# Groups of 384 nodes in columns in place of groups of 512 nodes in rows, in a three-layer graph network on one core

**Profile.** How to read it: one execution, slowest core, us unless ns; L and a number is a source line. 1 busy time by engine, 2 the same in 40 slices (tenths; PEclk the granted TensorE clock), 3 DMA queues, 4 the chain that set the end, 5 groups by cost and what they waited for, 6 DMA issues and landing times. The chain is left out here.

```text
span 3099.3 us, 68899 instructions
## 1 busy us (share of the span) xinstructions
PE 3004.1 (97%) x16291; PEld 2505.8 (81%) x16291; DVE 2411.4 (78%) x7005; ACT 1524.1 (49%) x3730; POOL 1671.1 (54%) x2172
## 2 busy tenths in 40 slices
PE   8999999999799999999979999999997999999998
PEld 6888888888688888888868888888886777777776
DVE  7777777777678888888868888888885877777777
ACT  3333333333244444444434444444444888888878
POOL 2333333333365555555545555555545777777775
PEclk9999999999999999999989999999998999999999
DMA  4445444454467777777757776777775676666665
GB/s 166 189 187 192 189 191 188 189 196 188 159 208 252 247 251 245 249 247 247 249 176 251 246 254 241 252 243 252 246 245 185 247 251 239 249 246 243 248 221 216
DMA packets 228455, 695.84 MB, mean 225 GB/s; under 512 B 56520, under 2 KB 59129, under 8 KB 228432
## 3 DMA queue, kind: packets, MB, share of 16 engines
q1 hardware_dynamic: 171984, 618.40, 55.0%
q0 software_dynamic: 56448, 77.18, 8.2%
HBM read 412.98 MB, written 359.48 MB: 249 GB/s over the span
## 5 line engine op out<-in xcount | busy, mean ns | idle before, releaser
L664 POOL DMA_INDIRECT gath<-t_tab,idx x1176 | 1195.9, 1017 | 541.2 <-issue 280.5
L246 PE MATMUL ps<-w_hi,hT_hi 128*128 128x512 f32 (+1 forms) x3136 | 1246.2, 397 | 0.3 <-DVE hT_lo L377 0.3
L246 PE MATMUL ps<-w_lo,hT_hi 128*128 128x512 f32 (+1 forms) x3136 | 1152.7, 368 | 0.0
L246 PE MATMUL ps<-w_hi,hT_lo 128*128 128x512 f32 (+1 forms) x3136 | 1150.8, 367 | 0.0
L246 PEld LDWEIGHTS ps<-w_hi,hT_hi 128*128 128x128 f32 x3136 | 593.4, 189 | 120.7 <-issue 1.1
L246 PEld LDWEIGHTS ps<-w_hi,hT_lo 128*128 128x128 f32 x3136 | 592.1, 189 | 107.5
L246 PEld LDWEIGHTS ps<-w_lo,hT_hi 128*128 128x128 f32 x3136 | 596.2, 190 | 72.3
L848 ACT ACTIVATE t_out<-ps 128x512 f32<-128x512 f32 x392 | 234.5, 598 | 823.9 <-PE ps L246 823.9
L364 POOL TENSOR_TENSOR t_out<-t_raw,bias 128x256 f32<-128x256 f32 x392 | 287.4, 733 | 541.9 <-ACT t_raw L342 541.9
L719 DVE SCALAR_TENSOR_TENSOR v_buf<-ps,inv_deg,in_buf 128x256 f32<-128x256 f32 x1176 | 520.3, 479 | 54.3 <-PE ps L784 35.7
L867 DVE TENSOR_TENSOR p_out<-ps,bias_p 128x512 f32<-128x512 f32 x392 | 271.2, 692 | 261.5 <-ACT t_out L848 261.4
(11 more groups left out here) (117 smaller groups left out, 3494.4 us busy)
## 6 DMA issues: line engine op xcount, KB each, us to landing
p_tab<-p_out SPq DMA_DIRECT2D x294, 512.0 KB, 4.3
t_tab<-t_out SPq DMA_DIRECT2D x294, 512.0 KB, 3.1
in_buf<-p_tab SPq DMA_DIRECT2D x294, 512.0 KB, 5.3
in_buf<-in_x SPq DMA_DIRECT2D x97, 512.0 KB, 3.2
x_buf<-in_x SPq DMA_DIRECT2D x97, 512.0 KB, 3.3
out<-p_out SPq DMA_DIRECT2D x97, 512.0 KB, 3.4
gath<-t_tab,idx POOLq DMA_INDIRECT x1176, 3.1
w_f<-in_L_gnn_W_self SPq DMA_DIRECT2D x3, 256.0 KB, 3.7
```

The source lines that it names most:

```text
L246: last = nc.tensor.matmul(out_ap, h[:, slot, tile, c, :], w[layer][:, c, :], start=start and n == 0, stop=n == 3 * C - 1)
L664: nc.gpsimd.indirect_dma_start(out=m.gath[:, 4 * h + n, :], out_offset=None, in_=m.t_tab[self.layer - 1][:, :], in_offset=bass.IndirectOff ...
```

**Starting point.**

| engine | busy us (share of the span) | instructions |
|---|---|---|
| PE (matmul) | 3004.1 (97%) | 16291 |
| DVE | 2411.4 (78%) | 7005 |
| POOL | 1671.1 (54%) | 2172 |
| ACT | 1524.1 (49%) | 3730 |

**Reference program.**

```python
edge_index = jnp.stack([src, dst])
dst, src = edge_index[0], edge_index[1]          # inside the network
h = x @ W_in + b_in
deg = jnp.maximum(segment_sum(1, dst), 1.0)[:, None]
for l in range(3):
    agg = segment_sum(h[src], dst) / deg
    h = relu(agg @ W_agg[l] + h @ W_self[l] + b_hid[l])
return layernorm(x + (h @ W_out + b_out))        # no scale, no shift
```

**Change tried.**

- Groups are of 384 nodes (131 groups of 3 tiles, one step per group). Edge buckets are of 192 nodes (262 of them, two per group), still with 128 slots each.
- The self product is computed with the weights stationary and 384 nodes moving, so P is stored transposed, features on partitions. The message product keeps nodes on partitions and now moves 256 columns.
- The sum of the gathered rows is computed with the gathered rows stationary and the one-hot matrix moving (256 columns, split in two parts, in the middle passes; 192 columns in float32 in the last), so the sum comes out transposed. The transposes of `v_buf` are gone; `v_buf` = sum + P is one operation of 768 elements. The division by the degree is put in the split of the gathered rows (middle) or the one-hot (last).
- Degrees are no longer counted with a matmul in the first pass; the first middle pass gets them by comparing slot tables.
- The last pass has the bias in fp32r instead of bf16, gathers two times per group instead of three, makes the one-hots on DVE alone, and has a new order of steps on ACT and DVE.
- The blocks between the passes are gone. If any bucket has more than 128 edges, a general path behind the last pass recomputes everything (5 phases over 391 tiles and 3 over the edges, one tile after another).

The diff, cut to its core:

```diff
-TPG = 4
+TPG = 3
 GROUP = P * TPG
+HALVES = 2
+SPAN = GROUP // HALVES
+COLS = C * GROUP
+WINDOW = 256
...
-def split_products(nc, m, out_ap, slot, tile, layer, start=True):
...
+def messages_product(nc, m, q, layer, bank, w0, bias=False):
+    lasts = []
+    for j in range(TPG):
+        out = m.ps[:, bank + j // 2, (j % 2) * D:(j % 2) * D + D]
+        if bias:
+            nc.tensor.matmul(out, m.ones_r[0:3, :], m.bo_3[0:3, :], start=True, stop=False)
+        n = 0
+        for c in range(C):
+            for h, w in ((m.hT_hi, m.w_hi), (m.hT_hi, m.w_lo), (m.hT_lo, m.w_hi)):
+                last = nc.tensor.matmul(out, h[:, q, c, j * P:(j + 1) * P], w[layer][:, c, w0:w0 + D],
+                                        start=n == 0 and not bias, stop=n == 3 * C - 1)
+                n += 1
...
+def self_product(nc, m, q, layer, bank):
+    for f in range(C):
+        out = m.ps[:, bank + f, 0:GROUP]
+        n = 0
+        for c in range(C):
+            for h, w in ((m.hT_hi, m.w_hi), (m.hT_lo, m.w_hi), (m.hT_hi, m.w_lo)):
+                last = nc.tensor.matmul(out, w[layer][:, c, f * P:(f + 1) * P], h[:, q, c, :],
+                                        start=n == 0, stop=n == 3 * C - 1)
+                n += 1
...
+    def make_v(self, dve, place, bank):
+        m, g, n, q = self.m, place.g, place.n, place.q
+        wait(dve, self.p_in[q], 16 * n + 16)
+        wait(dve, self.summed, g + 1)
+        self.nc.vector.tensor_tensor(
+            m.v_buf[:, q, :].rearrange("p (c n) -> p c n", c=C), m.ps[:, bank:bank + C, 0:GROUP],
+            m.in_buf[:, q, :].rearrange("p (c n) -> p c n", c=C), ALU.add).then_inc(self.v_done, 1)
...
 def last_pass(nc, m):
...
         @block.scalar
...
             def step(i, j):
-                g.split_hi(act, i, j)
-                mean_and_root(i, j)
-                normalise(i, j)
...
+            def mean_and_root(i, r):
+                if place := at(i, r, -1):
+                    g, s = place.g, place.q4
+                    wait(act, y_done, g + 1)
...
+            def step(i, r):
+                normalise(i, r)
+                mean_and_root(i, r)
+                if place := at(i, r, 1):
+                    a.split_hi(act, place, multiplied, signals=2)
...
         @block.vector
...
             def step(i, j):
-                invert, times_ve, times_rstd, factor, improve, shift = scales(i, j)
-                invert()
-                g.make_pick_odd(dve, i, j)
-                times_ve()
-                g.make_v(dve, i, j, between=times_rstd)
-                factor()
-                improve()
-                g.split_lo(dve, i, j)
-                shift()
-                residual(i, j)
...
+            def step(i, r):
+                make_pick(i, r)
+                scales(i, r)
+                residual(i, r)
+                if place := at(i, r, 1):
+                    a.make_v(dve, place, V)
+                    a.split_lo(dve, place)
...
         @block.tensor
...
+            def sum_per_node(i, r):
+                if place := at(i, r, 1):
+                    g, s = place.g, place.q4
+                    a.wait_gathered(pe, place)
+                    wait(pe, a.picked, g + 1)
+                    wait(pe, a.v_done, g)
+                    for h in range(HALVES):
+                        for c in range(C):
+                            last = nc.tensor.matmul(m.ps[:, V + c, h * SPAN:(h + 1) * SPAN],
+                                                    m.gath[:, HALVES * s + h, c * P:(c + 1) * P],
+                                                    m.pick_f[:, s % 2, h, :], start=True, stop=True)
+                    last.then_inc(a.summed, 1)
...
-        for layer in (1, 2):
-            add_overfull_buckets(nc, m, layer - 1)
-            middle_pass(nc, m, layer)
-        add_overfull_buckets(nc, m, LAYERS - 1)
-        last_pass(nc, m)
+        for layer in (1, 2):
+            middle_pass(nc, m, layer)
+        last_pass(nc, m)
+        general_path(nc, m)
```

More of the change, by code:

```diff
@@ L53, in wait, with __init__ @@
     engine.wait_ge(sem, count)
[L56 to L65, removed]
[L67 to L72 removed]
+class Place:
+    def __init__(self, g, n, q, n4, q4):
+        self.g, self.n, self.q, self.n4, self.q4 = g, n, q, n4, q4
@@ new lines, with __init__, at, run @@
+class Steps:
+    def __init__(self, unroll, groups):
+        self.unroll, self.groups = unroll, groups
+    def at(self, i, r, ahead):
+        o = r + ahead
+        g = self.unroll * i + o
+        if isinstance(g, int) and not 0 <= g < self.groups:
+            return None
+        u = self.unroll
+        return Place(g, (u // 2) * i + o // 2, o % 2, (i + o // 4) if u == 4 else None, o % 4)
+    def run(self, engine, step, lead=0, flush=0, loop=True):
+        u = self.unroll
+        first = -(-lead // u)
+        for i in range(-first, 0):
+            for r in range(u):
+                if u * i + r >= -lead:
+                    step(i, r)
+        end = (self.groups - 5) // u
+        for i in range(2):
+            for r in range(u):
+                step(i, r)
+        with engine.Fori(2, end) as i:
+            for r in range(u):
+                step(i, r)
+        for g in range(u * end, self.groups + flush):
+            step(g // u, g % u)
@@ new lines, in rows_of, with columns_of, rest_parts, load_rows @@
+def rows_of(table, g):
+    return table[bass.ds(g * GROUP, GROUP), :].rearrange("(p j) d -> p (j d)", j=TPG)
+def columns_of(table, g):
+    return table[bass.ds(g * P, P), :]
+def rest_parts(m):
+    first = (m.NG - 1) * GROUP
+    full, rest = divmod(m.N - first, TPG)
+    parts = []
+    if full:
+        parts.append((0, full, first, TPG))
+    if rest:
+        parts.append((full, full + 1, first + full * TPG, rest))
+    return parts
+def load_rows(m, sp, table, buf, q, g, sem):
+    if isinstance(g, int) and g == m.NG - 1:
+        for a, b, row, j in rest_parts(m):
+            sp.dma_start(buf[a:b, q, 0:j * D],
+                         table[row:row + (b - a) * j, :].rearrange("(p j) d -> p (j d)", j=j)).then_inc(sem, 16)
+    else:
+        sp.dma_start(buf[:, q, :], rows_of(table, g)).then_inc(sem, 16)
@@ new lines, in row_loads, with store_rows @@
+def row_loads(m, place):
+    extra = 16 * (len(rest_parts(m)) - 1) if isinstance(place.g, int) and place.g == m.NG - 1 else 0
+    return 16 * place.n + 16 + extra
+def store_rows(m, sp, table, buf, q, g, sem):
+    if isinstance(g, int) and g == m.NG - 1:
+        for a, b, row, j in rest_parts(m):
+            sp.dma_start(table[row:row + (b - a) * j, :].rearrange("(p j) d -> p (j d)", j=j),
+                         buf[a:b, q, 0:j * D]).then_inc(sem, 16)
+    else:
+        sp.dma_start(rows_of(table, g), buf[:, q, :]).then_inc(sem, 16)
@@ new lines, in messages_product @@
+def messages_product(nc, m, q, layer, bank, w0, bias=False):
[10 more added lines that the diff above has]
+                n += 1
+        if j > 0:
+            lasts.append(last)
+    return lasts
@@ L299, in first_pass_and_buckets, with column @@
         block = ctx.enter_context(nc.Block())
+        def column(i, e):
+            k = 3 * i + e
+            if isinstance(k, int) and not 0 <= k < EK:
+                return None
+            return k, e % 3
         @block.sync
         def _(sp):
[L303 to L312, removed]
+            def step(i, r):
+                if place := at(i, r, 1):
+                    g, q = place.g, place.q
+                    wait(sp, transposed, g + 1)
+                    if isinstance(g, int) and g + 2 >= m.NG:
                         wait(sp, stored[q], 32)
@@ L328, in _ @@
+            steps.run(sp, step, lead=1)
             for q in range(2):
-                sp.wait_ge(stored[q], 32 * NI)
+                sp.wait_ge(stored[q], 32 * ((m.NG + 1 - q) // 2))
         @block.scalar
         def _(act):
[L333 to L337, removed]
@@ new lines, in evacuate_p @@
+            def evacuate_p(i, r):
+                if place := at(i, r, 0):
+                    g, n, q = place.g, place.n, place.q
+                    wait(act, p_multiplied, g + 1)
+                    wait(act, stored[q], 32 * n)
+                    for f in range(C):
+                        last = nc.scalar.activation(m.p_out[:, q, f * GROUP:(f + 1) * GROUP],
+                                                    m.ps[:, PT + f, 0:GROUP], ACT.Identity,
+                                                    bias=m.bias_c[:, 0, f:f + 1])
+                    last.then_inc(p_evacuated, 1)
@@ L369, in _ @@
+            def step(i, r):
+                split_hi(i, r)
+                evacuate_p(i, r)
+            steps.run(act, step, lead=1)
         @block.vector
@@ new lines, in onehots, with slots @@
+            def onehots(i, e):
+                if edge := column(i, e):
+                    k, b = edge
+                    wait(dve, counted, k - 2)
```

(240 more changed lines are left out.)

1300 lines of the change are left out of this document (597 added, 703 removed).

**Outcome.** The changed kernel takes 33796.98 us (median of 4 runs, 33790.43 to 33816.58) against 3095.38 us: 10.92 times the time before (95% interval 10.90 to 10.93). The prediction was 3015 us.

What follows compares the result with a forecast made beforehand. TensorE was taken to bound all four passes before, and an ACT-DVE loop the last pass after. The sum 3094 - 75 - 60 - 10 + 75 = 3024 us was taken as 3015; no range, slower case near 3150.

Steps and rivals of the forecast that it cites:

- the middle passes: Second and third passes: six transposes fewer per group, sums over 2048 columns; 5.4 and 5.2 us per group, together 60 us less.
- the general path: Behind the last pass: a bucket above 128 edges would cost many milliseconds; not excluded, but held unlikely, without a numerical chance.
- The sum of the passes: Whole kernel: 3094 - 75 - 60 - 10 + 75 = 3024 us, taken as 3015 for possible better overlap.
- Products cost by their columns: All passes, TensorE: 0.23 us for 512 columns, 0.11 for 256; message and self products stay at 4.2 us per group.
- the blocks that fell away: Between the passes: removing these blocks gives 10 us.
- First pass 5.6 us a group: First pass: no degree matmul, fewer columns, a quarter fewer edge columns per node; 5.6 instead of 6.2 us, 75 us less.
- Last pass bound by a loop between ACT and DVE: Last pass: residual, norm sums, splits, one-hots and scales form a loop of 6.2 us against 5.6, 75 us more.
- Scales and residual may overlap better: Last pass, loop's end: possible better overlap of these two steps, the reason for taking 3015 instead of 3024 us.
- TensorE has about 3.3 us of work per group in the last pass: Last pass: PE is left about 3.3 us of work per group, while the ACT and DVE loop takes 6.2 us.
- The strongest case for slower: Last pass: dependent steps in the loop don't overlap, 7.2 us per group, time near 3150 us; no chance given.

**Why the prediction was wrong.**

**The main cause.** The prediction named the general path as a case, priced it at "many milliseconds" and then held it unlikely. That step failed. One bucket of 262 holds 130 edges for 128 slots, which raises the flag, and the whole network is computed again, one tile and one edge step after another: 30,746 us behind passes that were done at 3068 us. With the threshold alone moved from 128 to 130, which leaves two edges out, the kernel took 3074.6 us. With the nodes of a group laid out in another order, so that the fullest bucket holds 122 edges, nothing left out and the threshold as in the change, it took 3077.2 us. So the path is the whole slowdown: the rest of the change together leaves the kernel 0.7% faster than before.

**How the step should have gone.** The prediction had the numbers: 96 edges on average, deviation near 10, 262 buckets. 128 is then a bit over three deviations out. A Poisson count of mean 96 exceeds 128 with a chance of some 0.0008, so among 262 buckets one does some 18 times in 100. Each of those cases costs tens of milliseconds (30.7 here) against a gain forecast at 80 us, so "unlikely" was not enough to leave it out of the sum, and the input is fixed: a count of its edge list would have settled it. Before, buckets averaged 64 edges, deviation 8, so 128 was eight deviations away; the fullest had 87. The change took the average from 50% of the slots to 75% with the slots left at 128.

**The price of the path** wasn't worked out. Its form stands in the diff's description: 5 phases of 391 tiles and 3 walks of 196 steps over the edges, each a chain of transfers and operations without overlap. It measured 9.2 to 13.1 us a tile and 10.9 us a step. The kernel before with its threshold lowered so that one bucket counts as overfull took 10,031 us in one run, 11.8 us a step, so serial repair is dear in both designs, and the recomputation is 4.4 times the old correction.

**The sum of the passes** was right in direction and much too hopeful: with the path skipped the kernel took 20.6 us less than before by the medians (27.5 by the profiled spans), where 79 was forecast. Of the 51.5 us between forecast and spans, 18 are in the first pass, 28 in the last and 9 in an overlap that was assumed; the middle passes gave 3 more than forecast.

- *Products cost by their columns, so narrower messages and the 384-column self product cost what they did, 4.2 us a group.* Right: the 30 matmuls of a group took 4.3 us of TensorE in the first pass. The middle passes run at 5.43 and 5.19 us a group where 5.4 and 5.2 were forecast; with the handovers between passes they save 73.2 us, where 70 was forecast with the blocks that fell away.
- *First pass 5.6 us a group, 75 us less.* It runs at 5.80 us and gives 57.3 us. The forecast took off a quarter of the edge columns per node, and that was a misreading. An edge column is 128 of the 25,000 edges, and there are 196 of them in both kernels, spread over the same nodes: 97 for 193 tiles in 400 us before, 104 for 207 tiles after. A group with one column took 5.41 us in the trace and the one with two before it 6.13, so the quarter, 0.375 columns a group, is worth some 0.27 us (an estimate from these two groups), enough for the 0.2 us that are missing.
- *Last pass bound by a loop between ACT and DVE, 6.2 us a group, 75 us more.* The loop is real: residual, mean, squares, root, split high, split low (the two fp32r parts of the activations), then one-hots (the matrices that pick rows for the sums), scales (the norm's factors, once for two groups) and residual again. It takes 6.45 us a group, and the pass 103.0 us more than before. In a step without scales it is 5.90 us from one mean to the next: mean 0.24, squares, reads and root 1.82, split high 0.85, split low 1.02, one-hots 0.83, residual 1.14. Averaged over 400 us of the pass the mis-sized terms are the one-hots (0.68 us a group, forecast 0.5), the scales (0.67, forecast 0.55) and split low (1.01, forecast 0.9); mean, squares and root were right (2.06, forecast 2.1). With split high moved ahead of mean and root the pass went to 5.63 us a group and the kernel to 2969.2 us, 105.4 less than with only the path skipped. So the loss of the last pass hangs on the order of two calls on ACT. With them swapped it takes 754.3 us against 751.9 before, and what the kernel gains is all in the other three passes.
- *Scales and residual may overlap better, 9 us less.* They did not: the residual starts after the last of the seven scale operations has ended (2511.49 us and 2511.39 us in one such step).
- *TensorE has about 3.3 us of work per group in the last pass.* Too low; at the full granted clock it is 5.0 us. A tile's bias and products take 1.21 us:

```profile
3000.09 0.38 PE L331 MATMUL ps<-bo,ones_r 3*128 3x256 f32 x1
...
3001.30 0.38 PE L331 MATMUL ps<-bo,ones_r 3*128 3x256 f32 x1
```

That makes 3.6 us for three tiles, and the sums of gathered rows add 1.39 us: they are in float32, and each such matmul stands in the trace as two records, eight for the four of a group. How the 3.3 us was reached isn't on record; it is what three tiles' bias and products took before, at 1.11 us each. The fault had no effect on the time, for in this order of steps the pass waits elsewhere: DVE stood 2.1 us of each group for split high. It matters for what can follow, since with the two calls swapped a group takes 5.63 us, not far from TensorE's 5.0.

**Where the case for slower failed.** The strongest case for slower was the loop without overlap (near 3150 us), and the branch to the general path stood outside both it and the sum. When one outcome is ten times the other, a chance of 18 in 100 can't be folded into a point forecast; it has to be looked up or stated as a chance of its own.

**What to carry to other kernels.**

When a change alters the size of a bucket, tile or table, compare the fill with the capacity before and after, and count the real input's maximum where the input is fixed: a fallback that is never meant to run is priced by the chance that it does, times its cost. Give a fallback the scope of the fault; here 2 edges of 25,000 set off a recomputation of 50,000 nodes. And in a software pipeline, order each engine's steps so that what another engine waits for comes first: swapping two calls on ACT was worth 105 us, more than the first pass (57 us) or the two middle passes (73 us) gained by the whole change.

**What the runs showed of the hardware.**

DVE and POOL slowed each other in the last pass. DVE's split low (two operands in SBUF) took 1.10 us and its two one-hots (one operand in SBUF) 0.90 us while POOL gathered and then normalised; a group later, with POOL idle, they took 0.96 and 0.66:

```profile
3004.76 1.10 DVE L644 SCALAR_TENSOR_TENSOR hT_lo<-v_buf,hT_hi 128x768 fp32r<-128x768 f32 x1 [2.08 <-ACT hT_hi L638]
3005.78 0.90 DVE L971 TENSOR_SCALAR pick_f<-iota_w,lo,inv 128x192 f32<-128x192 f32 x2
...
3010.67 0.96 DVE L644 SCALAR_TENSOR_TENSOR hT_lo<-v_buf,hT_hi 128x768 fp32r<-128x768 f32 x1 [2.09 <-ACT hT_hi L638]
3011.55 0.66 DVE L971 TENSOR_SCALAR pick_f<-iota_w,lo,inv 128x192 f32<-128x192 f32 x2
```

POOL's own operation of 128x256 took 1.10 us beside them and 0.55 us beside the residual, which reads one operand from PSUM:

```profile
3000.97 0.55 POOL L908 TENSOR_SCALAR p_out<-y_buf,rstd,shift 128x256 f32<-128x256 f32 x1 [3.80 <-DVE shift L1011]
...
3005.18 1.10 POOL L908 TENSOR_SCALAR p_out<-y_buf,rstd,shift 128x256 f32<-128x256 f32 x1
```

From start to start, split low and one-hots together took 1.45 us with POOL idle, where the prediction had 1.4, and 1.85 us beside POOL, so this is a part of the loop that the prediction had too small (0.4 us in such a step), though no run took POOL's work away to measure it alone. The Trainium skill, "SBUF — State Buffer", section "SBUF: two separate sides", says that the two engines share a pair of ports under an exclusive lock, which a DVE operation with two SBUF inputs takes against a GpSimd one that reads SBUF. The trace agrees for split low and POOL's operation, each longer where they ran side by side. The one-hots have only one SBUF operand and were longer too, 0.24 us, which that rule on two inputs doesn't cover; no run here separates the cause.
